# Attention projections of the second batch element woven between the heads of the first, and an FFN loop turned by one tile

## The chip, the cores and the metric

One Trainium2 chip, 8 NeuronCores, the same program on each with its own two batch elements (2 x 2048 tokens of 1024). The metric is device microseconds of the slowest core, the median of several executions.

## The reference, cut to what matters

```python
x = L0_attn_query                                   # (16, 2048, 1024) f32
xn = _layernorm(x);  s = L0_attn(xn, ...)           # 16 heads, softmax over the head dimension
x = x + s * silu(L0_ffn(xn, w_gate, w_up, w_down))  # fp4-quantised input, weights and hidden layer
xn = _layernorm(x)
q, k, v = proj(Wq, bq), proj(Wk, bk), proj(Wv, bv)  # 16 heads of 64
s = chunked causal attention(q, k, v) @ Wo.T + bo
out = x + s * silu(xn @ sign(weight).T)
```

## The kernel before

Each core runs its 4096 tokens as 32 tiles of 128 through stages that follow each other: `emit_p0`, `emit_p1a`, `emit_p1b_gate`, `emit_p1b_up`, `emit_p1b_down`, `emit_p2a`, `emit_p2b`, `emit_p3`. There is no scheduler. A recorder (`Prog`) keeps operations in the order in which Python emits them, gives each engine its own in that order, and sets a semaphore wait wherever two operations overlap in a buffer. So an engine (or a DMA queue) that waits holds back all that was emitted behind it. SBUF scratch is four pools cut up by column offsets anew in each stage, so buffers of different stages that lie at the same offsets are ordered against each other too.

- `emit_p1b_up` (908), FFN up and quantisation of the hidden layer: per tile j, SP loads the transposed input (8 DMA transposes, two buffers) and the gate (`h`, two buffers); 6 groups of 8 matmuls go to PSUM banks 0 and 1 in turn, each followed by a VectorE multiply into `h`; then `fp4_quant_multi` (381) on two halves: VectorE and ScalarE steps, six GpSimd adds and multiplies, two last VectorE multiplies.
- `emit_p1b_down` (950): per tile 22 transposes of the quantised hidden layer, 44 matmuls. Its weight comes by 22 transposes (`load_wT`, 624) into the SBUF columns that the up weight held.
- `emit_p2a` (983): every second step i a LayerNorm over two tiles (`ln_tile2`, 650; all on VectorE but one square root), stored to DRAM; four steps later, per tile, 8 transposes and q, then k: 8 groups (`oc`) of 8 matmuls of 128 columns, each evacuated by one VectorE add. q and k of a tile share one SBUF buffer `qkb`: k's first evacuation waits until q's store has landed. PSUM: q takes bank `oc%4`, k `(oc+2)%4`.
- `emit_p2b` (1038): v and the second FFN, 4 groups of 8 matmuls of 512 columns per tile, banks 2 to 5.
- `emit_p3` (1084): per batch element 17 steps n, each `stage_load_norms(n)` (q/k/v loads; squares, f32 matmuls against a column of ones, square roots), `stage_jloop(n-1)` (40 score and 40 output matmuls with an exp between) and `stage_norm_evac(n-1)` (row sums, Ln, Exp, broadcast by 4 f32 matmuls `lb`, 4 multiplies `on`). After the 16 heads the output projection: 16 tiles of 16 matmuls, 6 VectorE operations and a store each. Then the second element.
- `load_l1_weight` (633) loads one 1024 x 1024 weight in 8 chunks through two f32 buffers at the start of `fpool` and converts each on VectorE (on ScalarE for WfT). `wA` and `wB` hold two weights at a time.

```python
    for bloc in range(B_PER_CORE):
        for n in range(NH + 1):
            ...
        for tl in range(NT_B):
```

Of the kernel before, what the change touches and what calls it, by code (L numbers as in the profile page):

```python
# [21 lines left out]
B_PER_CORE = 2  # L22
# [8 lines left out]
NH = 16  # L31
# [382 lines left out]
def build_prog(debug_taps=()):  # L414
# [55 lines left out]
    sb["bv_bc"] = P.sbuf("bv_bc", 128, D, F32)  # L470
    sb["attnT"] = P.sbuf("attnT", 128, B_PER_CORE * NH * HD, BF16)
    sb["wpool"] = P.sbuf("wpool", 128, 22528, BF16)
    sb["apool"] = P.sbuf("apool", 128, 18688, BF16)
    sb["fpool"] = P.sbuf("fpool", 128, 20480, F32)
    sb["bpool"] = P.sbuf("bpool", 128, 12288, BF16)

    pb = [P.psum(f"pb{i}", 128, 512) for i in range(8)]

# [429 lines left out]
def emit_p1b_up(ctx, wuT):  # L908
    P, sc, sb, pb = ctx["P"], ctx["sc"], ctx["sb"], ctx["pb"]
    f = Alloc(sb["fpool"])  # L910
    h = [f.take(I_FFN) for _ in range(2)]
    HB = I_FFN // 2
    qtmpd = [dict(w=None, A=f.take(HB), B=f.take(HB), C=f.take(HB),
                  D=f.take(HB), bm=f.take(HB // 16), rs=f.take(HB // 16))
             for _ in range(2)]
    bb = Alloc(sb["bpool"])
    xqT = [bb.take(D) for _ in range(2)]
    hqd = [bb.take(I_FFN) for _ in range(2)]
    nsub = (I_FFN + 511) // 512
    for j in range(NT):  # L920
        bj = j % 2
        xT = xqT[bj]
        ht = h[bj]
        hqb = hqd[bj]
        for ec in range(EC):
            dmat(P, "sync", xT.sub(0, 128, 128 * ec, 128 * (ec + 1)),
                 sc["xq"][128 * j:128 * (j + 1), 128 * ec:128 * (ec + 1)],
                 tag=f"p1u.xT{j}.{ec}")
        dma(P, "sync", ht, sc_x_tile(sc["gate_s"], j), tag=f"p1u.g{j}")
        for si in range(nsub):  # L930
            i0 = 512 * si
            nw = min(512, I_FFN - i0)
            pv = pb[si % 2][0:128, 0:nw]
            for ec in range(EC):
                mm(P, pv, xT.sub(0, 128, 128 * ec, 128 * (ec + 1)),
                   wuT.sub(0, 128, I_FFN * ec + i0, I_FFN * ec + i0 + nw),
                   start=(ec == 0), stop=(ec == EC - 1), tag=f"p1u.mm{j}.{si}.{ec}")
            tt(P, ht.sub(0, 128, i0, i0 + nw), ht.sub(0, 128, i0, i0 + nw),
               pv, ALU.mult, tag=f"p1u.h{j}.{si}")
        jobs = []  # L940
        for hf in range(2):
            t = dict(qtmpd[hf])
            t["w"] = ht.sub(0, 128, HB * hf, HB * (hf + 1))
            jobs.append((hqb.sub(0, 128, HB * hf, HB * (hf + 1)),
                         ht.sub(0, 128, HB * hf, HB * (hf + 1)), t))
        fp4_quant_multi(P, jobs, tag=f"p1u.q{j}")
        dma(P, "gpsimd", sc_x_tile(sc["hq"], j), hqb, tag=f"p1u.st{j}")


def emit_p1b_down(ctx, wdT):  # L950
    P, io, sc, sb, pb = ctx["P"], ctx["io"], ctx["sc"], ctx["sb"], ctx["pb"]
# [28 lines left out]
        dma(P, "gpsimd", sc_x_tile(sc["x1"], j), g, tag=f"p1d.st{j}")  # L980


def emit_p2a(ctx, WqTs, WkTs):
    P, sc, sb, pb = ctx["P"], ctx["sc"], ctx["sb"], ctx["pb"]
    f = Alloc(sb["fpool"])
    x1t2 = [f.take(2 * D) for _ in range(2)]
# [4 lines left out]
    xT = [bb.take(D) for _ in range(2)]  # L991
    qkd = [bb.take(D) for _ in range(2)]
    lag = 4
    for i in range(NT + lag):
        if i < NT and i % 2 == 0:
            i2 = i // 2
            b = i2 % 2
            x2 = x1t2[b]
            dma(P, "sync", x2, sc["x1"][256 * i2:256 * (i2 + 1), 0:D],
                tag=f"p2.x{i2}",  # L1000
                src_fn=lambda ap: ap.rearrange("(a p) c -> p a c", p=128))
            fs = Alloc(sb["fpool"]); fs.off = smalls
# [35 lines left out]
def emit_p2b(ctx, WvTs, WfTs):  # L1038
# [45 lines left out]
def emit_p3(ctx, WoTs):  # L1084
# [24 lines left out]
    def stage_load_norms(bloc, n):  # L1109
# [72 lines left out]
    def stage_norm_evac(bloc, n):  # L1182
# [3 lines left out]
        act(P, rl, rl, AF.Ln, tag=f"p3.rln{bloc}.{n}")  # L1186
        act(P, rl, rl, AF.Exp, scale=-1.0, tag=f"p3.rlx{bloc}.{n}")
        for q4 in range(4):
            pv = pb[1][0:64, 0:512]
            mm(P, pv, sb["ones_row"][0:1, 0:64],  # L1190
               rl.sub(0, 1, 512 * q4, 512 * (q4 + 1)), True, True,
               tag=f"p3.lb{bloc}.{n}.{q4}")
# [12 lines left out]
                View(opair.buf, 0, 128, opair.c0, opair.c1),  # L1205
                tag=f"p3.ost{bloc}.{oc}")

    for bloc in range(B_PER_CORE):
        for n in range(NH + 1):
            if n < NH:  # L1210
                stage_load_norms(bloc, n)
            if n >= 1:
                stage_jloop(bloc, n - 1)
                stage_norm_evac(bloc, n - 1)
        for tl in range(NT_B):
            jt = bloc * NT_B + tl
            bj = tl % 2
            ot = obt[bj]
# [10 lines left out]
            for half in range(2):  # L1229
                pv = pb[half][0:128, 0:512]  # L1230
                for oc in range(EC):
# [106 lines left out]
```

How the kernel before makes its waits and increments, by code:

```python
            def run(eng):  # L222
                wm = {}
                if n_pre and ename != "sync" and "sync" in dpool:
                    for i in range(n_pre):
                        eng.wait_ge(dpool["sync"][i % RSEM_Q["sync"]], 16)
                        wm[("dq", "sync", i % RSEM_Q["sync"])] = 16
                for o in per_engine[ename]:
                    for p in o.wait_edges:
                        if p.is_dma:
                            key, val = dma_key_val(p, consumer=True)
                            sem = dpool[p.engine][key[2]]
                        else:
                            key = "e_" + p.engine
                            val = p.inc_count
                            sem = sems[key]
                        if wm.get(key, 0) >= val:
                            continue
                        eng.wait_ge(sem, val)
                        wm[key] = val
                    if o.is_dma:
                        key, val = dma_key_val(o, consumer=False)
                        if val > 0 and wm.get(key, 0) < val:
                            eng.wait_ge(dpool[o.engine][key[2]], val)
                            wm[key] = val
                    instr = o.fn(eng)
                    if o.is_dma:
# [7 lines left out]
                            n_r = (cnt - 1 - r) // R + 1 if r < cnt else 0  # L255
                            if n_r > 0:
                                eng.wait_ge(dpool[q][r], 16 * n_r)
```

## Time and profile before

| | us |
|---|---|
| median of 2 runs | 10068.2 (10067.6 to 10068.8) |
| the profiled execution | 10056.3 |
| its span, slowest core | 10054.4 |
| spans of the 8 cores | 10028.4 to 10054.4 |
| `emit_p1b_up` | about 3136 to 4831 |
| `emit_p1b_down` | about 4816 to 5787 |
| `emit_p2a`, with its weights | about 5775 to 6449 |
| `emit_p2b`, with its weights | about 6449 to 6849 |
| heads of element 0, output projection, heads of element 1, output projection | from 6879, 8348, 8463, 9932 |

Stages are told apart by the first and last DMA of their tensors. Within a stage the timeline gives the rhythm: the distance between two equal rows is the period, and the idle time in brackets with its releaser says which wait ends last. PEclk is the granted TensorE clock as a share of 2.4 GHz; 0.50 is the lower of its two levels, 1.2 GHz.

### The profile page before, as it was taken

How to read it: one execution, taken by the hardware profiler on the slowest of the kernel's cores; microseconds unless marked ns; L12 is line 12 of the kernel's file. 1: busy time of each engine (PE TensorE's matmuls, PEld its weight loads, DVE VectorE, ACT ScalarE, POOL GpSimd, SP SyncE). 2: the span in 40 equal slices, each digit the busy share in tenths (PEclk: the TensorE clock that was granted, in tenths of full speed). 3: DMA queues.
4: the chain of work that ended last, by engine and by line, in shares of the span. 5: the costliest groups of instructions: out<-in, count | busy, mean ns of one | idle time of the engine just before them, and what ended most of it. 6: DMA issues, size and time to landing. Idle time of an engine off the chain costs nothing.

```text
span 10054.4 us, 77418 instructions; the slowest of 8 cores (10028.4 to 10054.4 us)
## 1 busy us (share of the span) xinstructions
PE 4504.1 (45%) x17654; PEld 1617.8 (16%) x17838; DVE 3965.9 (39%) x5097; ACT 2288.9 (23%) x3335; POOL 1867.7 (19%) x908
## 2 busy tenths in 40 slices
PE   0222223553244122222455535575666665666566
PEld 0111102331111011100111135431110011111011
DVE  4566525436542555555100055312222224222323
ACT  2222223333221222112000000011333331333332
POOL 2222204316432444444100001110000000000000
PEclk8665656787667666656666667786555556555556
DMA  3111113242223111111322232332000004000003
GB/s 110 47 53 48 42 52 101 93 122 102 83 85 108 46 49 47 45 47 40 86 80 76 80 107 83 95 96 50 14 12 9 14 9 126 12 12 11 12 14 119
DMA packets 680255, 612.04 MB, mean 61 GB/s; under 512 B 577532, under 2 KB 578172, under 8 KB 670598
## 3 DMA queue, kind: packets, MB, share of 16 engines
q1 hardware_dynamic: 622662, 369.29, 14.2%
q0 software_dynamic: 57152, 237.80, 6.6%
q8 instruction: 164, 2.69, 0.1%
q14 instruction: 277, 2.27, 0.1%
HBM read 269.87 MB, written 237.76 MB: 50 GB/s over the span
## 4 chain that ended last, share of the span: by engine, by line
PE 27%; DVE 23%; issue 20%; SPq 10%; ACT 8%; DMA 7%; POOL 4%; DVEq 1%; ACTq 0%; POOLq 0%
PE pb L354 27%; SPq L278 10%; ACT fpool L319 5%; DVE fpool L292 4%; POOL fpool L303 4%; DVE fpool L333 4%; DVE fpool L343 3%; DVE fpool L303 3%; DVE bpool L375 3%; DVE fpool L375 3%; ACT apool L319 2%; DVE fpool L291 1%; DMA qf<-bpool 1%; DVE apool L303 1%; DMA bpool<-xn_bf 1%
## 5 line engine op out<-in xcount | busy, mean ns | idle before, releaser
L354 PE MATMUL pb<-wpool,bpool 128*128 128x512 bf16 (+1 forms) x6868 | 1977.9, 438 | 2602.4 <-DVE fpool L303 1258.3
L319 ACT ACTIVATE fpool<-fpool 128x1408 f32<-128x1408 f32 (+7 forms) x913 | 1077.0, 1223 | 3629.5 <-DVE fpool L375 2086.7
L303 POOL TENSOR_TENSOR fpool<-fpool 128x1408 f32<-128x1408 f32 (+2 forms) x420 | 1546.9, 3703 | 1554.6 <-DVE fpool L291 1548.0
L354 PEld LDWEIGHTS pb<-wpool,bpool 128*128 128x128 bf16 x7040 | 756.3, 109 | 3800.4 <-issue 3335.1
L354 PE MATMUL pb<-apool 128*65 128x512 bf16 (+7 forms) x2560 | 1088.8, 558 | 363.8 <-DVE apool L303 282.9
L292 DVE TENSOR_SCALAR fpool<-fpool 128x1408 f32<-128x1408 f32 (+7 forms) x1108 | 876.4, 830 | 140.2 <-ACT fpool L319 118.4
L375 DVE TENSOR_TENSOR bpool<-fpool 128x1024 bf16<-128x1024 f32 (+2 forms) x204 | 429.0, 2123 | 1046.8 <-POOL fpool L303 1012.2
L319 ACT ACTIVATE apool<-pb 128x512 bf16<-128x512 f32 (+3 forms) x1280 | 668.6, 533 | 655.1 <-PE pb L354 645.4
L354 PE MATMUL pb<-bpool,wpool 128*128 128x128 bf16 x6144 | 487.1, 245 | 668.6 <-DVE bpool L291 251.7
L343 DVE COPY fpool<-pb 1x512 f32<-1x512 f32 (+1 forms) x512 | 341.3, 680 | 954.5 <-PE pb L354 953.5
L354 PE MATMUL pb<-fpool,ones_col 64*1 64x512 f32 x512 | 476.5, 1031 | 500.0 <-DVE fpool L303 318.5
L333 DVE TENSOR_REDUCE fpool<-fpool 128x88 f32<-128x1408 f32 (+5 forms) x302 | 515.8, 1722 | 407.2 <-ACT fpool L319 304.8
L303 DVE TENSOR_TENSOR fpool<-fpool 128x512 f32<-128x512 f32 (+2 forms) x352 | 260.6, 741 | 886.7 <-DMA fpool<-s_tm 800.6
L354 PEld LDWEIGHTS pb<-bpool,wpool 128*128 128x128 bf16 x6144 | 443.3, 111 | 717.6 <-issue 699.7
L271 POOL DMA_DIRECT2D obsc<-apool x16 | 8.5, 533 | 2958.7 <-DVE apool L303 2958.7
L303 DVE TENSOR_TENSOR apool<-apool,tri_sb 128x128 bf16<-128x128 bf16 x512 | 115.2, 225 | 1078.0 <-ACT apool L319 859.2
L319 ACT ACTIVATE fpool<-pb 128x512 f32<-128x512 f32 x320 | 181.4, 573 | 1491.4 <-PE pb L354 1491.4
L354 PEld LDWEIGHTS pb<-apool 128*65 128x65 bf16 (+1 forms) x2560 | 241.3, 131 | 1259.9 <-issue 1247.6
L354 PE MATMUL pb<-bpool 128*64 128x64 bf16 x512 | 33.0, 240 | 886.0 <-DVE bpool L375 886.0
L303 DVE TENSOR_TENSOR fpool<-fpool,pb 128x512 f32<-128x512 f32 (+1 forms) x256 | 164.0, 650 | 589.1 <-PE pb L354 377.9
L354 PE MATMUL pb<-fpool,ones_row 1*64 1x512 f32 x256 | 247.6, 1068 | 290.3 <-ACT fpool L319 199.9
L375 DVE TENSOR_TENSOR fpool<-fpool 128x2048 f32<-128x2048 f32 (+3 forms) x206 | 362.5, 1782 | 7.0 <-DVE fpool L333 0.2
(67 smaller groups left out, 2029.8 us busy)
## 6 DMA issues: line engine op xcount, KB each, us to landing
gate_s<-fpool POOLq DMA_DIRECT2D x32, 1408.0 KB, 5.8
fpool<-gate_s SPq DMA_DIRECT2D x32, 1408.0 KB, 6.0
hq<-bpool POOLq DMA_DIRECT2D x32, 704.0 KB, 3.4
fpool<-x_in SPq DMA_DIRECT2D x16, 1024.0 KB, 5.9
xn_tm<-fpool POOLq DMA_DIRECT2D x16, 1024.0 KB, 5.2
xn_bf<-bpool POOLq DMA_DIRECT2D x32, 512.0 KB, 4.0
bpool<-xn_bf SPq DMA_TRANSPOSE x1024, 2.3
fpool<-xn_tm SPq DMA_DIRECT2D x32, 512.0 KB, 3.5
```

Of the source, the lines that this page charges most:

```text
L271: return e.dma_start(out=dap, in_=sap)
L278: return e.dma_start_transpose(_d.ap, _s.ap)
L291: return e.tensor_scalar(_d.ap, _s.ap, k1, None, _o0, **kw)
L292: return e.tensor_scalar(_d.ap, _s.ap, k1, k2, _o0, _o1, **kw)
L303: return e.tensor_tensor(dap, aap, bap, _op)
L319: return e.activation(_d.ap, _s.ap, _f, **kw)
L333: return e.tensor_reduce(_d.ap, sap, AX.X, _op, **kw)
L343: return e.tensor_copy(_d.ap, _s.ap)
L354: return e.matmul(_o.ap, _l.ap, _r.ap, start=_st, stop=_sp)
L375: return e.tensor_tensor(dap, sap, map_, _op)
```

## The change

1. `emit_p1b_up`: the loop body is split; tile j's matmuls and multiplies are emitted before the quantisation of tile j-1.
2. `emit_p2a` and `emit_p2b` take a range of tiles and run once per batch element; `emit_p2a` uses PSUM banks 0 and 1 alone, `emit_p2b` too; in `emit_p3` the norms move to bank 2 and `lb` to bank 3, both shared with the scores.
3. Order: projections of element 0; Wo (now in `bpool`); then the 17 head steps of element 0, put into a list from which `drain_side` (820) emits one ahead of each step of `emit_p2a` for element 1, whose weights Wq and Wk are loaded a second time; then `emit_p2b` for element 1 with Wv and Wf loaded a second time (no head step is left by then); then the head steps of element 1, one output-projection tile of element 0 behind each of the first 16; last the output projection of element 1.

```diff
-    sb["apool"] = P.sbuf("apool", 128, 18688, BF16)
+    sb["apool"] = P.sbuf("apool", 128, 18560, BF16)
-    sb["bpool"] = P.sbuf("bpool", 128, 12288, BF16)
+    sb["bpool"] = P.sbuf("bpool", 128, 14336, BF16)
...
+    for j in range(NT + 1):
+        if j < NT:
+            stage_mm(j)
+        if j >= 1:
+            stage_quant(j - 1)
...
-def emit_p2a(ctx, WqTs, WkTs):
+def emit_p2a(ctx, WqTs, WkTs, t0=0, t1=NT, drain=0):
...
-    for i in range(NT + lag):
-        if i < NT and i % 2 == 0:
+    for i in range(t0, t1 + lag):
+        if drain:
+            drain_side(ctx, drain)
+        if i < t1 and i % 2 == 0:
...
-                pv = pb[(oc + (0 if nm == "q" else 2)) % 4][0:128, 0:128]
+                pv = pb[oc % 2][0:128, 0:128]
...
+    def head_iter(bloc, n):
+        if n < NH:
+            stage_load_norms(bloc, n)
+        if n >= 1:
+            stage_jloop(bloc, n - 1)
+            stage_norm_evac(bloc, n - 1)
...
+        load_l1_weight(ctx, wA, "WqT", scale=0.125, tag="l1q")
+        load_l1_weight(ctx, wB, "WkT", tag="l1k")
+        emit_p2a(ctx, wA, wB, 0, NT // 2)
+        load_l1_weight(ctx, wA, "WvT", tag="l1v0")
+        load_l1_weight(ctx, wB, "WfT", sign=True, tag="l1f0")
+        emit_p2b(ctx, wA, wB, 0, NT // 2)
+        wO = View(ctx["sb"]["bpool"], 0, 128, 6144, 6144 + EC * D)
+        load_l1_weight(ctx, wO, "WoT", tag="l1o")
+        emit_p3(ctx, wO)
+        ctx["p3"]["queue_heads"](0)
+        load_l1_weight(ctx, wA, "WqT", scale=0.125, tag="l1q1")
+        load_l1_weight(ctx, wB, "WkT", tag="l1k1")
+        emit_p2a(ctx, wA, wB, NT // 2, NT, drain=1)
+        load_l1_weight(ctx, wA, "WvT", tag="l1v1")
+        load_l1_weight(ctx, wB, "WfT", sign=True, tag="l1f1")
+        emit_p2b(ctx, wA, wB, NT // 2, NT, drain=1)
+        drain_side(ctx, 99)
+        ctx["p3"]["queue_outproj"](0)
+        ctx["p3"]["run_heads"](1, drain=1)
+        drain_side(ctx, 99)
+        ctx["p3"]["outproj"](1)
```

The end of `emit_p1b_up` on VectorE (L303 with `pb` multiplies a tile's matmul groups into `h`, L333 begins a quantisation, L375 into `bpool` ends it), before:

```order
L375 TENSOR_TENSOR bpool<-fpool 128x1408 x2
L303 TENSOR_TENSOR fpool<-fpool,pb 128x512 x5
L303 TENSOR_TENSOR fpool<-fpool,pb 128x256
L333 TENSOR_REDUCE fpool<-fpool 128x88 x2
L292 TENSOR_SCALAR fpool<-fpool 128x88 x2
```

and after, where the multiplies of the last tile stand one whole quantisation earlier:

```order
L303 TENSOR_TENSOR fpool<-fpool,pb 128x512 x5
L303 TENSOR_TENSOR fpool<-fpool,pb 128x256
L333 TENSOR_REDUCE fpool<-fpool 128x88 x2
L292 TENSOR_SCALAR fpool<-fpool 128x88 x2
L348 RECIPROCAL fpool<-fpool 128x88 x2
L375 TENSOR_TENSOR fpool<-fpool 128x1408 x2
L292 TENSOR_SCALAR fpool<-fpool 128x1408 x8
L291 TENSOR_SCALAR fpool<-fpool 128x1408 x2
L292 TENSOR_SCALAR fpool<-fpool 128x1408 x4
L291 TENSOR_SCALAR fpool<-fpool 128x1408 x2
L375 TENSOR_TENSOR bpool<-fpool 128x1408 x2
L333 TENSOR_REDUCE fpool<-fpool 128x88 x2
```

Each quantisation stands whole between two tiles' multiplies, as before; it now belongs to the tile before. At the end two quantisations follow each other without multiplies between.

The passage from one head step of element 0 to the next on VectorE (64x512 into `apool` is `on`, 64x2048 the first square of the next norms), before:

```order
L343 COPY fpool<-pb 64x512 x4
L303 TENSOR_TENSOR apool<-pb,fpool 64x512 x4
L303 TENSOR_TENSOR fpool<-apool 64x2048
L343 COPY fpool<-pb 1x512 x4
L303 TENSOR_TENSOR fpool<-apool 64x2048
```

and after, at an even step i of `emit_p2a` (at an odd one only the row of 16 evacuations is added):

```order
L303 TENSOR_TENSOR apool<-pb,fpool 64x512 x4
L333 TENSOR_REDUCE fpool<-fpool 128x2
L303 TENSOR_TENSOR fpool<-fpool 128x2048
L333 TENSOR_REDUCE fpool<-fpool 128x2
L291 TENSOR_SCALAR fpool<-fpool 128x2
L303 TENSOR_TENSOR fpool<-fpool 128x2
L292 TENSOR_SCALAR fpool<-fpool 128x2
L303 TENSOR_TENSOR fpool<-fpool 128x2
L348 RECIPROCAL fpool<-fpool 128x2
L375 TENSOR_TENSOR fpool<-fpool 128x2048 x2
L291 TENSOR_SCALAR bpool<-pb,bias_pp 128x128 x16
L303 TENSOR_TENSOR fpool<-apool 64x2048
```

The LayerNorm and the 16 evacuations stand between the end of a head and the start of the next one's norms.

SP's queue at the same place (64x2048 and 128x16x64 are a head's q, k and v), before:

```order
L271 DMA apool<-qf 64x2048
L271 DMA apool<-kf 64x2048
L271 DMA apool<-vsc 128x16x64
L271 DMA apool<-qf 64x2048
L271 DMA apool<-kf 64x2048
```

and after:

```order
L271 DMA apool<-qf 64x2048
L271 DMA apool<-kf 64x2048
L271 DMA apool<-vsc 128x16x64
L271 DMA fpool<-x 128x2x1024
L278 DMA_TRANSPOSE bpool<-xn_bf 128x128 x8
L271 DMA apool<-qf 64x2048
```

The input of a LayerNorm and the 8 transposes of a tile stand ahead of the next head's loads.

## Rows read from the trace of the kernel before

**Rows 1.** Windows: emit_p2a, inner loop, output projection, next norms (PE/PEld/DVE/ACT/POOL busy, PEclk, DMA, GB/s)

```profile
5830.00:6430.00 600.00, 315.83 (x3928) 292.59 (x3929) 346.56 (x648) 35.09 (x33) 65.08 (x77) 0.76 0.30 83
...
7307.00:7352.00 45.00, 33.50 (x80) 7.43 (x79) 8.83 (x19) 23.87 (x42) 0.00 (x0) 0.50 0.00 0
8351.00:8462.00 111.00, 70.18 (x250) 26.34 (x256) 64.27 (x95) 0.00 (x0) 7.98 (x15) 0.85 0.93 266
8462.80:8497.00 34.20, 14.89 (x16) 0.88 (x16) 14.60 (x14) 5.10 (x3) 0.53 (x1) 0.50 0.20 36
```

**Rows 2.** Timeline, one head to the next: start, us, engine, line, operation [idle <-releaser]

```profile
7278.57 2.48 DVE L303 TENSOR_TENSOR apool<-pb,fpool 64x512 bf16<-64x512 f32 x4
7281.08 2.28 DVE L303 TENSOR_TENSOR fpool<-apool 64x2048 f32<-64x2048 bf16 x1
...
7372.85 2.27 DVE L303 TENSOR_TENSOR fpool<-apool 64x2048 f32<-64x2048 bf16 x1
```

**Rows 3.** Timeline of emit_p1b_up, VectorE, the end of a quantisation

```profile
4090.18 5.95 DVE L375 TENSOR_TENSOR bpool<-fpool 128x1408 bf16<-128x1408 f32 x2 [15.60 <-POOL fpool L303]
```

**Rows 4.** Timeline from emit_p1b_up to emit_p1b_down; last row: SP's waits, 4730 to 4820

```profile
4787.59 3.14 DVE L333 TENSOR_REDUCE fpool<-fpool 128x88 f32<-128x1408 f32 x2
...
4816.11 29.21 SPq L278 DMA_TRANSPOSE bpool<-hq  x22
...
4824.51 6.02 DVE L375 TENSOR_TENSOR bpool<-fpool 128x1408 bf16<-128x1408 f32 x2 [15.53 <-POOL fpool L303]
...
4846.69 29.23 SPq L278 DMA_TRANSPOSE bpool<-hq  x22
...
SPq L239 <- PE pb L354: 82.6, 5, 40.9
```

**Rows 5.** Timeline, weight loads: Wq's and Wk's last conversions, emit_p2a's end, emit_p2b's start

```profile
5807.24 0.69 DVE L291 TENSOR_SCALAR wpool<-fpool 128x1024 bf16<-128x1024 f32 x1 [2.43 <-DMA fpool<-WqT]
...
5829.27 0.69 DVE L343 CAST wpool<-fpool 128x1024 bf16<-128x1024 f32 x1 [2.02 <-DMA fpool<-WkT]
...
6448.19 0.35 DVE L291 TENSOR_SCALAR bpool<-pb,bias_pp 128x128 bf16<-128x128 f32 x1 [0.17 <-DVE bpool L291]
...
6488.09 1.76 PE L354 MATMUL pb<-wpool,bpool 128*128 128x512 bf16 x3 [40.08 <-ACT wpool L319]
```

**Rows 6.** Timeline of emit_p2a, VectorE: a LayerNorm, q and k of two tiles, the next LayerNorm

```profile
6052.74 2.28 DVE L333 TENSOR_REDUCE fpool<-fpool 128x2 f32<-128x2048 f32 x1
...
6065.35 1.12 DVE L291 TENSOR_SCALAR bpool<-pb,bias_pp 128x128 bf16<-128x128 f32 x4
...
6067.82 0.35 DVE L291 TENSOR_SCALAR bpool<-pb,bias_pp 128x128 bf16<-128x128 f32 x1 [0.50 <-PE pb L354]
...
6073.99 2.90 DVE L291 TENSOR_SCALAR bpool<-pb,bias_pp 128x128 bf16<-128x128 f32 x8 [4.15 <-DMA qf<-bpool]
...
6090.91 2.28 DVE L333 TENSOR_REDUCE fpool<-fpool 128x2 f32<-128x2048 f32 x1
```

**Rows 7.** Timeline of emit_p2a, a LayerNorm's square root: the first LayerNorm, and a later one

```profile
5842.62 1.28 ACT L319 ACT_TABLE_LOAD   x1 [59.72 <-DVE fpool L303]
...
5844.22 0.17 DVE L348 RECIPROCAL fpool<-fpool 128x2 f32<-128x2 f32 x1 [1.68 <-ACT fpool L319]
...
6098.86 0.17 DVE L348 RECIPROCAL fpool<-fpool 128x2 f32<-128x2 f32 x1 [0.40 <-ACT fpool L319]
```

**Rows 8.** Output projection: timeline from the last head to the next; last row: groups by line

```profile
8345.02 2.48 DVE L303 TENSOR_TENSOR apool<-pb,fpool 64x512 bf16<-64x512 f32 x4
...
8398.27 1.89 PE L354 MATMUL pb<-wpool,apool 128*128 128x512 bf16 x8 [2.96 <-DVE fpool L303]
...
8462.86 2.28 DVE L303 TENSOR_TENSOR fpool<-apool 64x2048 f32<-64x2048 bf16 x1
...
L303 DVE TENSOR_TENSOR fpool<-pb,bo_bc 128x512 f32<-128x512 f32 x64 | 44.1, 689 | 84.2 <-DMA out<-fpool 57.1 <-PE pb L354 27.1
```

**Rows 9.** Timeline of emit_p2a, SP: the 8 transposes of a tile

```profile
6114.09 10.69 SPq L278 DMA_TRANSPOSE bpool<-xn_bf  x8
```

More of the change, by code:

```diff
@@ L919, in emit_p1b_up, with stage_mm @@
     nsub = (I_FFN + 511) // 512
-    for j in range(NT):
+    def stage_mm(j):
         bj = j % 2
@@ L939, in emit_p1b_up, with stage_quant @@
                pv, ALU.mult, tag=f"p1u.h{j}.{si}")
+    def stage_quant(j):
+        bj = j % 2
+        ht = h[bj]
+        hqb = hqd[bj]
         jobs = []
@@ L1008, in emit_p2a @@
         j = i - lag
-        if j < 0:
+        if j < t0:
             continue
@@ L1035, in emit_p2a, with emit_p2b @@
                 src_fn=lambda ap: ap.rearrange("p (o c) -> p o c", c=128))
-def emit_p2b(ctx, WvTs, WfTs):
+def emit_p2b(ctx, WvTs, WfTs, t0=0, t1=NT, drain=0):
     P, sc, sb, pb = ctx["P"], ctx["sc"], ctx["sb"], ctx["pb"]
@@ L1044, in emit_p2b @@
     vbd = [bb.take(D) for _ in range(2)]
-    for j in range(NT):
+    for j in range(t0, t1):
+        if drain:
+            drain_side(ctx, drain)
         bj = j % 2
@@ L1056, in emit_p2b @@
         for half in range(2):
-            pv = pb[2 + half][0:128, 0:512]
+            pv = pb[half][0:128, 0:512]
             for ec in range(EC):
@@ L1073, in emit_p2b @@
         for half in range(2):
-            pv = pb[4 + half][0:128, 0:512]
+            pv = pb[half][0:128, 0:512]
             for ec in range(EC):
@@ L1124, in stage_load_norms @@
         for si in range(nsub):
-            pv = pb[0][0:1, 0:512]
+            pv = pb[2][0:1, 0:512]
             mm(P, pv, sb["ones_col"][0:64, 0:1],
@@ L1133, in stage_load_norms @@
         for si in range(nsub):
-            pv = pb[0][0:1, 0:512]
+            pv = pb[2][0:1, 0:512]
             mm(P, pv, sb["ones_col"][0:64, 0:1],
@@ L1188, in stage_norm_evac @@
         for q4 in range(4):
-            pv = pb[1][0:64, 0:512]
+            pv = pb[3][0:64, 0:512]
             mm(P, pv, sb["ones_row"][0:1, 0:64],
@@ L1206, in stage_norm_evac, with queue_heads, run_heads, outproj @@
                 tag=f"p3.ost{bloc}.{oc}")
-    for bloc in range(B_PER_CORE):
-        for n in range(NH + 1):
[L1210 to L1214, printed above, removed]
+    def head_iter(bloc, n):
[4 more added lines that the diff above has]
+            stage_norm_evac(bloc, n - 1)
+    def queue_heads(bloc):
+        for n in range(NH + 1):
+            ctx["side"].append(lambda _b=bloc, _n=n: head_iter(_b, _n))
+    def run_heads(bloc, drain=0):
+        for n in range(NH + 1):
+            head_iter(bloc, n)
+            if drain:
+                drain_side(ctx, drain)
+    def outproj(bloc):
         for tl in range(NT_B):
+            outproj_tile(bloc, tl)
+    def outproj_tile(bloc, tl):
             jt = bloc * NT_B + tl
@@ L1243, in emit_p3, with queue_outproj @@
             dma(P, "gpsimd", sc_x_tile(io["out"], jt), s1, tag=f"p3.out{jt}")
+    def queue_outproj(bloc):
+        for tl in range(NT_B):
+            ctx["side"].append(lambda _b=bloc, _t=tl: outproj_tile(_b, _t))
+    ctx["p3"] = dict(queue_heads=queue_heads, run_heads=run_heads,
+                     outproj=outproj, queue_outproj=queue_outproj)
 def build_full(debug_taps=(), upto=99):
@@ L1283, in build_full @@
         emit_p1b_down(ctx, wBig)
-    if upto >= 5:
+    if upto >= 5 and upto < 6:
         load_l1_weight(ctx, wA, "WqT", scale=0.125, tag="l1q")
@@ L1287, in build_full @@
         emit_p2a(ctx, wA, wB)
-        load_l1_weight(ctx, wA, "WvT", tag="l1v")
-        load_l1_weight(ctx, wB, "WfT", sign=True, tag="l1f")
-        emit_p2b(ctx, wA, wB)
+        load_l1_weight(ctx, wC, "WvT", tag="l1v")
+        load_l1_weight(ctx, wD, "WfT", sign=True, tag="l1f")
+        emit_p2b(ctx, wC, wD)
     if upto >= 6:
-        load_l1_weight(ctx, wA, "WoT", tag="l1o")
-        emit_p3(ctx, wA)
+        load_l1_weight(ctx, wA, "WqT", scale=0.125, tag="l1q")
[19 more added lines that the diff above has]
+        ctx["p3"]["outproj"](1)
     return ctx
```

1 line of the change is left out of this document (removed).

## The prediction

> **What bounds the kernel now.** I read the time by stages, then the windows, then the timeline of one period of each stage that the change touches. The heads fill some 2940 us. In their inner loop TensorE is busy 33.5 of 45 us at a granted clock of 0.50, ScalarE 23.9, VectorE 8.8 [rows 1]. The reader is to see there that no engine is full: a head is a chain. From the first square of one head's norms to the next one's are 7372.85 - 7281.08 = 91.8 us, and the square starts where the last `on` multiply ends, without a gap [rows 2]. So what the change puts between two heads on VectorE lengthens the chain, unless it falls into a wait. `emit_p1b_up` is a chain as well: at the end of a quantisation VectorE stands 15.6 us until GpSimd has added and multiplied [rows 3]. `emit_p1b_down` goes at the pace of SP's queue: 22 transposes take 29.2 us and follow each other [rows 4]. `emit_p2a` goes at VectorE's: LayerNorm, evacuations, and twice per tile pair a wait for a store of q [rows 6].
>
> **The change part by part.**
>
> *Loop of `emit_p1b_up`, 0.* The two VectorE rows that wait for GpSimd still end each quantisation, and the next tile's multiplies stand behind them, as before; the 15.6 us are not filled. 32 quantisations and 32 blocks of multiplies follow each other on one engine in either order. The gate of tile j+2 is still loaded when quantisation j has read its buffer, and is now needed right behind that quantisation instead of a tile later; that read ends before GpSimd's work, which leaves it over 15.6 us. Half a microsecond per tile either way is my bound: -16 to +16.
>
> *Passage to `emit_p1b_down`, -30.* SP waited 82.6 us for matmuls of the up stage while it loaded the down weight, so that this weight was ready at 4816.1 only [rows 4]. Now the last tile's matmuls are done before the last two quantisations, not before one. One without multiplies takes 4787.6 to 4830.5, 43 us; so the weight's 22 transposes, some 29 us if they cost what a tile's 22 do, run beside the last but one, and tile 0's 29 us mostly beside the last. Tile 1's transposes then begin near 4810 plus 3 us for the later start of the first quantisation, but the last six of them wait for the last store of the hidden layer, at about 4837. They end near 4846 instead of 4846.7 + 29.2 = 4875.9. The stage is at SP's pace from there. Bounds -40 and 0.
>
> *Second load of Wq, Wk, Wv, Wf, +85.* One chunk is converted every (5829.27 - 5807.24) / 8 = 2.75 us when the loads stream [rows 5]: 16 chunks, 44 us, with nothing beside them, since all of the heads is emitted behind them. Between the last evacuation of `emit_p2a`, 6448.5, and the first matmul of `emit_p2b` lie 39.6 us [rows 5]; this now comes twice, +40. Bounds 70 (VectorE's memsets, 7 us, and the first loads lie beside the stream) and 95.
>
> *Two PSUM banks instead of four, element 0, +16.* Behind the LayerNorm four groups stand ready and are evacuated in 1.12 us, behind the store wait eight in 2.90; a group that is not ready costs 0.35 + 0.50 = 0.85 us [rows 6]. Two fewer ready groups cost 2 x (0.85 - 0.28) = 1.1 us per half at most; TensorE hides it where it streams. 32 halves: 0 to +36. I take half a microsecond.
>
> *`emit_p2a` of element 1 between heads, +35.* Before, a pair of tiles takes 6090.91 - 6052.74 = 38.2 us, of which the LayerNorm 12.6 and each tile 12.8 [rows 6]. All of it was on VectorE's chain already; it moves, it does not vanish. 13 tiles now stand behind a head. TensorE is strict in order too: it can run two groups ahead beside `on`, then it waits. So q costs 0.6 for these, 0.5 of start and six groups at 0.85, later 0.5: about 5.1; the store 4.2; k about 4.5; with its last evacuation some 14.5 us, +1.8 per tile, 23 in all. If the clock stays at 0.50 for all of it: 6 x 0.85 twice, 17.2, +57. The LayerNorm's square root now comes behind an Exp, so it needs a table load: 1.68 us of waiting instead of 0.40 [rows 7], 8 x 1.28 = 10. SP's order costs nothing: x and the transposes go out while an inner loop runs, 40 us ahead of their use. If TensorE comes out of a tile at the higher clock, a head's first f32 matmuls get cheaper: -1 us per tile. Bounds -10 and +90.
>
> The Trainium skill ("ScalarE: Activation LUTs", "What ACT_TABLE_LOAD costs") adds a drain to the load and has 2.66 us for a switch of tables; by that the square roots would cost 21 us. The trace disagrees: its load is 1.28 us and the wait grows by just that [rows 7].
>
> *Output projection of element 0 between heads, -23.* From the last `on` (8347.5) to the next norms (8462.86) lie 115.4 us [rows 8], 7.2 per tile at a DMA share of 0.93 [rows 1]. Beside a head its loads and stores are hidden. What stays is VectorE: six operations of 0.69 us [rows 8], 4.1 us with nothing to wait for; but 8 matmuls take 1.89 us at the higher clock [rows 8] and twice that at 0.50, so the second half is late: 5.8 us per tile, 16 x 5.8 = 93. Bounds -45 (4.4 per tile) and 0.
>
> *No cost:* `emit_p2b` on two banks (every bank is emptied one group before it is needed again) and the norms' and `lb`'s new banks (the first score waits 0.9 us longer for a bank, but its exp waits for ScalarE anyway).
>
> Sum: 0 - 30 + 85 + 16 + 35 - 23 = +83. The profiled execution took 10056.3, so 10139; the median of runs stands 11.9 above it, hence 10151, +0.8%. With every term at its end: -41 to +232.
>
> **The rivals.**
>
> *Not slower.* The weights' second loads lie partly beside other work and the tiles cost what they did: 70 - 30 - 23 - 10 = +7, about 10075. For it: SP is far ahead of VectorE at the end of each stage. Against: chunks land into two buffers, and each waits for the conversion before [rows 5].
>
> *Real overlap, faster.* The tiles run in the heads' waits: two times 12.8 us per pair and the output projection vanish: 101 + 0 - 30 - 205 - 115 = -249, 9820. For it: TensorE and VectorE stand idle in much of each head. Against: the order shown with the change, every engine gets a tile only behind a whole head.
>
> *The heads' clock rises, faster.* The Trainium skill ("TensorE: Matmul & The Clock Gate", "Part 1: The HAM clock gate") says that idleness throttles TensorE and activity releases it; by that rule dense tiles between heads would lift the heads. As a mechanism here: matmuls at 2.4 GHz halve the 33.5 busy us of an inner loop, ScalarE's 23.9 become its bound, some 15 us per head, 29 heads, -435, with the sum 9716. Against, in rows: the output projection has 0.85, the norms right behind it 0.50, and each inner loop stands behind such norms [rows 1]. By that rule the norms themselves throttle it again; the trace agrees with this half.
>
> *SP held back, slower by over 2%.* x of a LayerNorm goes into scratch that a head's squares and sums use. If it were released only after the inner loop, the tile's 8 transposes and the next head's loads would stand behind it in the queue, and each tile would show its 10.7 us [rows 9] and a load. 13 x (10.7 + 4) = +191 on top of the sum: 10342. It decides where x is issued later than the end of the inner loop. Against: the last reader of those columns is done before the inner loop starts.
>
> **How the numbers follow.** The forecast, 10151, has 0.72; not slower 0.14; overlap 0.03; clock 0.03; SP 0.08. Not all terms go to one end: 10040 to 10250 holds the first two and leaves the rest out. 2% is about what a measurement of this kernel tells from no change: 9867 and 10270. Faster takes the overlap and the clock, 0.06; slower takes SP's 0.08 less a part that stays below, 0.07; within 2% is 0.87.
>
> **What would show it.** Right: `emit_p1b_up` keeps its 53 us per tile (1695 us over 32 tiles); the second tile of `emit_p1b_down` begins its transposes near 4812; two more weight stretches of some 44 and 40 us with TensorE idle; heads of element 0 with a tile at about 92 + 14.5 us, with a LayerNorm as well about 120; heads of element 1 about 97.6; PEclk 0.50 in every inner loop. Wrong: a tile that adds under 8 us (overlap), an inner loop under 35 us (clock), transposes issued behind the end of an inner loop (SP), or an up period that moved by more than a microsecond.

## The result

The changed kernel takes 10177.93 us (median of 7 runs, 10168.76 to 10207.05), the kernel before beside it 10062.95 (6 runs): ratio 1.0121, 95% interval 1.0107 to 1.0135. The forecast was 10151 and no change beyond 2%; the time lies inside its range, and the sum of +83 came out as +115. A second comparison, with the experiments, gave 1.0109 (1.0093 to 1.0124).

Windows of the changed kernel, slowest core (columns as in [rows 1]): `emit_p2a` of element 0; two heads with a LayerNorm and two tiles between them; an inner loop, 45 us as in [rows 1]; the heads of element 1 with the output projection of element 0.

```profile
5816.00:6172.00 356.00, 186.16 (x2048) 163.33 (x2048) 182.14 (x338) 18.19 (x17) 33.29 (x39) 0.73 0.26 72
7119.00:7348.00 229.00, 138.48 (x464) 42.67 (x464) 74.34 (x126) 64.32 (x94) 4.84 (x6) 0.54 0.10 23
7283.30:7328.30 45.00, 34.10 (x80) 7.40 (x80) 9.21 (x21) 24.02 (x42) 0.00 (x0) 0.50 0.11 31
8515.00:10060.00 1545.00, 990.23 (x1920) 184.68 (x1920) 479.02 (x752) 495.08 (x734) 12.79 (x24) 0.53 0.12 30
```

Beside [rows 1]: the clock in the inner loop stays at 0.50, with TensorE busy 34.1 of 45 us where it was 33.5. `emit_p2a` of sixteen tiles fills 354 us of its window, from the first LayerNorm to the last eviction (an eviction, or evacuation, is VectorE's read of a PSUM bank); the 32 tiles before took 613.5, a half of them 307.

VectorE in one cut between two heads. It answers to [rows 6], which show the same work before:

```profile
7119.10 2.29 DVE L333 TENSOR_REDUCE fpool<-fpool 128x2 f32<-128x2048 f32 x1
...
7128.44 0.17 DVE L348 RECIPROCAL fpool<-fpool 128x2 f32<-128x2 f32 x1 [1.79 <-ACT fpool L319]
...
7134.72 0.35 DVE L291 TENSOR_SCALAR bpool<-pb,bias_pp 128x128 bf16<-128x128 f32 x1 [1.01 <-PE pb L354]
7135.57 0.35 DVE L291 TENSOR_SCALAR bpool<-pb,bias_pp 128x128 bf16<-128x128 f32 x1 [0.50 <-PE pb L354]
...
7143.37 0.61 DVE L291 TENSOR_SCALAR bpool<-pb,bias_pp 128x128 bf16<-128x128 f32 x2 [4.03 <-DMA qf<-bpool]
...
7149.57 2.27 DVE L303 TENSOR_TENSOR fpool<-apool 64x2048 f32<-64x2048 bf16 x1
```

The LayerNorm takes 14.0 us (7133.10 - 7119.10), the tile 16.5: it ends where the next head's first square starts, and nothing of it lies beside the head. The reader should look at the row at 7143.37: after the wait for q's store *two* evictions stand ready, where [rows 6] have eight in one run of 2.90 us. Here k's evictions run to 7149.57, 6.2 us. TensorE does not stand still in them. Windows of q's and of k's evictions in this cut, and last of the eight evictions of [rows 6] in the kernel before:

```profile
7133.50:7140.00 6.50, 6.24 (x64) 6.04 (x64) 2.31 (x7) 1.75 (x1) 0.77 (x2) 0.60 0.22 83
7143.80:7149.60 5.80, 5.26 (x48) 5.04 (x48) 2.23 (x8) 0.00 (x0) 0.00 (x0) 0.55 0.00 0
...
6074.00:6077.00 3.00, 2.24 (x35) 2.07 (x35) 2.52 (x8) 0.00 (x0) 0.00 (x0) 1.00 0.02 5
```

In the cut TensorE is busy 11.5 of 12.3 us at a granted clock of 0.60 and 0.55; in the eight evictions before it had 1.00. So VectorE's waits of 0.50 us are for groups that TensorE is still at.

The stores that end two heads each (GpSimd, [idle <-releaser]) give the period:

```profile
7119.79 0.56 POOL L271 DMA_DIRECT2D obsc<-apool  x1 [90.97 <-DVE apool L303]
...
7348.57 0.56 POOL L271 DMA_DIRECT2D obsc<-apool  x1 [90.65 <-DVE apool L303]
```

That is 228.8 us where two heads alone take 183.5 ([rows 2], twice): 45.3 for a LayerNorm and two tiles.

The weight stretch in front of `emit_p2b` of element 1, VectorE: the last eviction of k, the last conversion of Wv, the first eviction of v.

```profile
8289.02 0.35 DVE L291 TENSOR_SCALAR bpool<-pb,bias_pp 128x128 bf16<-128x128 f32 x1 [0.50 <-PE pb L354]
...
8306.92 0.69 DVE L343 CAST wpool<-fpool 128x1024 bf16<-128x1024 f32 x1 [1.96 <-DMA fpool<-WvT]
...
8337.43 0.69 DVE L303 TENSOR_TENSOR bpool<-pb,bv_bc 128x512 bf16<-128x512 f32 x1 [29.82 <-DMA bpool<-xn_bf]
```

SP's queue in the same stretch shows why the wait at 8337.43 ends with a transpose and not with a weight:

```profile
8267.73 35.18 SPq L271 DMA_DIRECT2D fpool<-WvT  x8
8305.05 19.92 SPq L271 DMA_DIRECT2D fpool<-WfT  x8
8325.02 15.14 SPq L278 DMA_TRANSPOSE bpool<-xn_bf  x12
```

Two more rows are from the start of element 1's heads: a wait the forecast did not have, and the first evictions of a projection tile.

```profile
8515.89 2.28 DVE L303 TENSOR_TENSOR fpool<-apool 64x2048 f32<-64x2048 bf16 x1 [7.54 <-DMA g<-fpool]
...
8550.05 0.69 DVE L303 TENSOR_TENSOR fpool<-pb,bo_bc 128x512 f32<-128x512 f32 x1
...
8554.45 2.28 DVE L303 TENSOR_TENSOR fpool<-apool 64x2048 f32<-64x2048 bf16 x1
```

Scratch `q2` of the heads lies on columns from which `emit_p2b` still stores its gate: 7.54 us. This output tile takes 8554.45 - 8550.05 = 4.4 us and waits for nothing, neither a matmul nor a load; over all sixteen the mean is about 4.7.

### The profile page after: what moved, and what is told of

Its sections match the earlier page's. It is cut to its first block, busy times and chain, and to the rows that moved or that the text cites. A ratio compares the mean times of both kernels' runs of the same rounds, so it can differ in the third digit from the quotient of the medians.

```text
span 10182.3 us, 77439 instructions; the slowest of 8 cores (10147.1 to 10182.3 us)
## 1 busy us (share of the span) xinstructions
PE 4617.4 (45%) x17838; PEld 1672.2 (16%) x17838; DVE 3988.4 (39%) x5121; ACT 2298.7 (23%) x3344; POOL 1868.1 (18%) x908
## 3 DMA queue, kind: packets, MB, share of 16 engines
q1 hardware_dynamic: 627270, 386.07, 14.5%
## 4 chain that ended last, share of the span: by engine, by line
PE 28%; DVE 23%; issue 20%; SPq 9%; ACT 8%; DMA 7%; POOL 4%; DVEq 1%; ACTq 0%; POOLq 0%
PE pb L354 28%; SPq L278 9%; ACT fpool L319 5%; DVE fpool L333 4%; DVE fpool L292 4%; POOL fpool L303 4%; DVE fpool L303 3%; DVE fpool L343 3%; DVE bpool L375 3%; DVE fpool L375 3%; ACT apool L319 2%; DVE fpool L291 1%; DMA qf<-bpool 1%; DVE apool L303 1%; DMA bpool<-xn_bf 1%
## 5 line engine op out<-in xcount | busy, mean ns | idle before, releaser
L354 PE MATMUL pb<-wpool,bpool 128*128 128x512 bf16 (+1 forms) x7040 | 2023.5, 440 | 2578.6 <-DVE fpool L303 1214.7
L303 POOL TENSOR_TENSOR fpool<-fpool 128x1408 f32<-128x1408 f32 (+2 forms) x420 | 1546.8, 3703 | 1553.6 <-DVE fpool L291 1547.0
L354 PE MATMUL pb<-bpool,wpool 128*128 128x128 bf16 x6144 | 551.2, 261 | 714.3 <-DVE bpool L291 302.6
L375 DVE TENSOR_TENSOR bpool<-fpool 128x1024 bf16<-128x1024 f32 (+2 forms) x204 | 428.5, 2120 | 1047.3 <-POOL fpool L303 1012.7
L333 DVE TENSOR_REDUCE fpool<-fpool 128x88 f32<-128x1408 f32 (+5 forms) x302 | 515.8, 1722 | 403.3 <-ACT fpool L319 303.9
L354 PEld LDWEIGHTS pb<-bpool,wpool 128*128 128x128 bf16 x6144 | 491.1, 119 | 799.0 <-issue 779.7
L303 DVE TENSOR_TENSOR fpool<-fpool 128x512 f32<-128x512 f32 (+2 forms) x352 | 260.5, 740 | 850.6 <-DMA fpool<-s_tm 766.0
L303 DVE TENSOR_TENSOR apool<-apool,tri_sb 128x128 bf16<-128x128 bf16 x512 | 115.1, 225 | 1074.1 <-ACT apool L319 846.4
L303 DVE TENSOR_TENSOR fpool<-fpool,pb 128x512 f32<-128x512 f32 (+1 forms) x256 | 164.0, 650 | 610.0 <-PE pb L354 398.1
L375 DVE TENSOR_TENSOR fpool<-fpool 128x2048 f32<-128x2048 f32 (+3 forms) x206 | 362.5, 1781 | 7.2 <-issue 0.2
L291 DVE TENSOR_SCALAR fpool<-fpool 128x1408 f32<-128x1408 f32 (+5 forms) x408 | 269.5, 682 | 187.9 <-ACT fpool L319 173.6
```

Source lines behind the costliest of these rows:

```text
L291: return e.tensor_scalar(_d.ap, _s.ap, k1, None, _o0, **kw)
L303: return e.tensor_tensor(dap, aap, bap, _op)
L333: return e.tensor_reduce(_d.ap, sap, AX.X, _op, **kw)
L354: return e.matmul(_o.ap, _l.ap, _r.ap, start=_st, stop=_sp)
L375: return e.tensor_tensor(dap, sap, map_, _op)
```

## Experiments

Differences below are against the kernel before, as (ratio - 1) x the median of before beside it, with the 95% interval as ±; the changed kernel stands at +115 and, in the later comparison, +110. Each group of experiments ran on another chip, beside the kernel before; where two of them are subtracted, both intervals count.

**Four banks again** in the changed kernel's `emit_p2a`:

```
-                pv = pb[oc % 2][0:128, 0:128]
+                pv = pb[(oc + (0 if nm == "q" else 2)) % 4][0:128, 0:128]
```

> Only edit to the changed kernel: the projections of the queries and keys of both batch elements (emit_p2a) rotate over the four PSUM banks of the kernel before instead of two. The changed kernel stands at +115 us over the kernel before. Theory T (each pair of tiles takes 44.5 us on two banks where it took 38.1 on four, and this is the term that was sized too small; what stands between the heads pays it as well): the stores of the keys of element 0 are 38 us apart for each pair of tiles, two heads with one normalization and two tiles take about 222 instead of 228.8 us, and the kernel takes 16 pairs x 6.4 = 80 to 100 us less, +15 to +35 over the kernel before. Rival R (the extra time comes from cutting the work between the heads, and banks cost the 16 us forecast for element 0): pair of element 0 near 42 us, kernel +85 to +115. Risk to T: two of the four banks are also those of the heads' scores and norms, so a tile between heads may wait for them; then element 0 gains and element 1 does not, +65.

Ratio 1.0008 (0.9999 to 1.0017), +8 ± 9: this one line gives back 102 of 110 us (107 of 115), a little more than the 80 to 100 expected. Two of GpSimd's stores of k with four pairs of tiles between them, in this kernel:

```profile
5906.81 0.89 POOL L271 DMA_DIRECT2D kf<-bpool  x1 [7.87 <-DVE bpool L291]
...
6060.43 0.89 POOL L271 DMA_DIRECT2D kf<-bpool  x1 [6.13 <-DVE bpool L291]
```

and in the changed kernel:

```profile
5918.05 0.89 POOL L271 DMA_DIRECT2D kf<-bpool  x1 [8.85 <-DVE bpool L291]
...
6095.50 0.89 POOL L271 DMA_DIRECT2D kf<-bpool  x1 [9.47 <-DVE bpool L291]
```

(6060.43 - 5906.81) / 4 = 38.4 us for a pair against 44.4. Between heads the period of two heads falls from 228.7 to 220.7 (stores of `obsc`, mean of five), 8 us for a pair of tiles where element 0 gains 6: the scores' use of banks 2 and 3 does not show as a cost.

**Two banks in the kernel before**, the same line the other way round, nothing else:

> Only edit to the kernel before: emit_p2a rotates over two PSUM banks instead of four. T: 16 pairs of tiles x 6.4 us = +85 to +100 us over the kernel before, the key stores 44.5 us apart. R (the forecast's term for one element, 16 us, taken twice): +32 us or less, stores about 40 us apart.

Ratio 1.0085 (1.0073 to 1.0098), +86 ± 13, as theory T had it. The forecast's 16 us for one element would have made 32. The cost needs no interleaving. VectorE's waits for a group of `emit_p2a` (us in all, times, longest), in the kernel before and here:

```profile
DVE bpool L291 <- PE pb L354: 87.8, 176, 1.1
...
DVE bpool L291 <- PE pb L354: 189.8, 382, 1.1
```

A wait is 0.50 us in both, and there are 206 more of them: 102 us. Of the eight groups of a half tile VectorE waits for 2.75 on the mean with four banks and for 6.0 with two.

**Half of the reload left out** (the two `load_l1_weight` calls `l1v1` and `l1f1` go):

> The changed kernel without the second load of the value and gate weights: element 1's values and gates are projected with the query and key weights that are still in place, so the load of 8 MB from DRAM with its casts is left out and nothing else. T (the loads run with every other engine idle, 40 us for this pair of weights): 40 us less than the changed kernel, +75 over the kernel before (+65 to +85). R (the loads are partly hidden behind the last heads' tail): 15 us less at most, +100 or more.

Ratio 1.0057 (1.0044 to 1.0071), +57 ± 14, some 55 less than the changed kernel where 40 were expected; T is right and too small. From the last eviction of k to the first of v lie 2.3 us here (8283.08 to 8285.36) instead of 48.4. The loads hold more than themselves: with them in SP's queue the first tile's eight transposes wait behind the last load, about 10 us more. That makes 46 of the 55; the rest is within the interval.

**The order of `emit_p1b_up` put back:**

```
-    for j in range(NT + 1):
-        if j < NT:
-            stage_mm(j)
-        if j >= 1:
-            stage_quant(j - 1)
+    for j in range(NT):
+        stage_mm(j)
+        stage_quant(j)
```

> The changed kernel with the order of emit_p1b_up put back (matmuls and quantization of a tile together). T (the turned order only moves the last quantization beside the transposes of the down weights on SP's queue: 33 us of passage; in the loop it changes nothing): 33 us more than the changed kernel, +148 over the kernel before, the loop at 53 us for each tile. R1 (the passage is taken back later): within 10 us of the changed kernel, +105 to +125. R2 (the loop itself had gained and something else lost): +170 or more.

Ratio 1.0136 (1.0122 to 1.0149), +137 ± 13, 22 to 27 more than the changed kernel. By time alone R1 is not far off; the trace decides. SP's transposes of the third tile of `emit_p1b_down` start 4887.17 - 4839.03 = 48.1 us behind the last store of `hq` here, and 4839.48 - 4825.54 = 13.9 in the changed kernel: 34 us of passage, and it stays won to the end of that stage, which goes at SP's pace.

**The heads of element 0 in one piece**, in front of `emit_p2a` of element 1:

```
-        emit_p2a(ctx, wA, wB, NT // 2, NT, drain=1)
+        drain_side(ctx, 99)
+        emit_p2a(ctx, wA, wB, NT // 2, NT)
```

> The changed kernel with the sixteen heads of element 0 run in one piece ahead of the second load of the query and key weights, so that nothing of element 1 stands between them; all else as in the changed kernel (two banks, reload, output projection of element 0 between the heads of element 1). T (a tile between two heads runs after them and hides nothing; a pair of tiles costs 45.3 us between heads and 44.5 alone): the same as the changed kernel within 20 us, +95 to +135 over the kernel before, the heads of element 0 at 91.8 us each in one piece. R (interleaving hides part of the projections behind the heads' dependency waits, and the extra banks and loads only covered this up): 50 us or more above the changed kernel, +165 or more. R2 (cutting in costs more than it seems, tables and cold starts): 30 us or more below it, +85 or less.

Beside it the changed kernel itself:

> The changed kernel itself beside the other runs on the same chip, so that they are compared with it and not across chips: +115 over the kernel before (+100 to +130).

1.0101 (1.0084 to 1.0118), +102 ± 17, against 1.0109, +110 ± 16. Wq and Wk are still loaded ahead of the heads, other than the expectation says; only the tiles moved behind them. R falls. By time R2 lies at the edge of the interval (8 less, some 23 either way); in the trace two heads take 183.5 us and a pair of tiles 44.3, so the 45.3 between heads are 1 us more a pair than in one piece. Interleaving the projections with the heads is worth next to nothing either way.

**The projection of element 0 in one piece** in the changed kernel (`outproj(0)`, then `run_heads(1)` without drain):

> The changed kernel with the output projection of element 0 put back in one piece, ahead of the heads of element 1. T (the tile between two heads finds its loads already there, 4.5 us instead of 7.2): 43 us more than the changed kernel, +150 to +165 over the kernel before. R (the gain in the trace is noise of where the clock stands): within 15 us of the changed kernel, +95 to +125.

Ratio 1.0131 (1.0112 to 1.015), +132 ± 19: 17 to 22 more than the changed kernel, between T's 43 and R's nothing; the interval, +113 to +151, reaches into both ranges, so the time does not decide. In the traces the piece adds 94.6 us ahead of element 1's second head and takes 63.4 off the rest of its heads, net 31. Part of what is missing is at the start: here the piece follows `emit_p2b`, and the wait of 7.54 us is gone. The rest was not followed up.

**The gaining parts alone.** Projections once for all 32 tiles with four banks and one load, heads of element 0 in one piece, turned `emit_p1b_up`, output projection of element 0 between the heads of element 1:

```
         emit_p2a(ctx, wA, wB)
...
         emit_p2b(ctx, wA, wB)
...
+        ctx["p3"]["run_heads"](0)
+        ctx["p3"]["queue_outproj"](0)
+        ctx["p3"]["run_heads"](1, drain=1)
```

> Built from the two parts of the change that the traces show as gains: the turned order of emit_p1b_up, and the output projection of element 0 between the heads of element 1. The projections run once for all 32 tiles, with the four banks and the single load of the kernel before, and the heads of element 0 run in one piece. T: -33 (passage) and -43 (16 tiles at 4.5 us less each) against the kernel before, -76 (-50 to -95). R (the output projection between heads is cheap only because the changed kernel had its weights and tables arranged otherwise): -33, -20 to -45.

Ratio 0.992 (0.9905 to 0.9934), -81 ± 15, as T had it: passage and output projection together are worth 81 us.

**A buffer for k of its own** on top of that:

```
-    qkd = [bb.take(D) for _ in range(2)]
+    qkd = [bb.take(D) for _ in range(4)]
...
+            qkb = qkd[2 * bj + bcol]
```

> The kernel of the run before, with a buffer of its own for the keys in emit_p2a, so that the first eviction of the keys no longer waits some 4 us in each of 32 tiles for the store of the queries to have read the shared buffer. T (that wait is on the path: VectorE and TensorE both stand still in it): up to 32 x 4 = 128 us less, with some of it taken by TensorE, which had worked ahead on free banks: 90 to 125 less, -165 to -200 against the kernel before, a pair of tiles at 31 us instead of 38. R (the transposes of the next tile, 10.7 us each on SP's queue, or the store take over): 40 us less or nothing, the pair at 36 us or more.

Ratio 0.9802 (0.9787 to 0.9818), -199 ± 16. The wait of [rows 6] at 6073.99 is gone, and a pair takes 30.7 us (stores of k, mean over 7 pairs), 38 before. VectorE, last evictions of a pair and its LayerNorm, in this kernel:

```profile
6062.47 3.03 DVE L291 TENSOR_SCALAR bpool<-pb,bias_pp 128x128 bf16<-128x128 f32 x7 [0.17 <-PE pb L354]
6065.98 3.41 DVE L291 TENSOR_SCALAR bpool<-pb,bias_pp 128x128 bf16<-128x128 f32 x8 [0.48 <-PE pb L354]
6069.31 2.27 DVE L333 TENSOR_REDUCE fpool<-fpool 128x2 f32<-128x2048 f32 x1
```

**The output projection inside the heads' waits**, on top of that: two of its matmuls behind each norm matmul.

```
             pv = pb[2][0:1, 0:512]
...
+            for _ in range(2):
+                if mms:
+                    mms.pop(0)()
             copy(P, ssq.sub(0, 1, 512 * si, 512 * (si + 1)), pv,
```

> The kernel with its own key buffer (-199 us against the kernel before), with the output projection of element 0 cut smaller: of tile n-1 two matmuls stand behind each of the eight norm matmuls of head n, where TensorE waits 0.93 us for VectorE's copy each time, the three VectorE operations of the first half behind copies of the key norms, those of the second half in the inner loop. T (work between heads hides nothing because every head is one chain from loads to store; work inside the chain's waits hides all of it): 15 tiles x 4.5 us = 68 less, 40 to 75 less, -240 to -275 against the kernel before. R (two matmuls take as long as the wait or longer at the low clock, and the copies and sums meet on VectorE): within 15 us of the kernel it starts from, -185 to -215.

Ratio 0.9737 (0.9719 to 0.9754), -265 ± 18, 66 less than without (some 24 either way). Two heads with two tiles inside take 183.4 us, as two heads alone: the tiles cost nothing. What the change wanted is to be had, inside a head's chain and not between two.

**Two banks for the norms and broadcasts** (without the step before):

```
-            pv = pb[2][0:1, 0:512]
+            pv = pb[2 + si % 2][0:1, 0:512]
...
-            pv = pb[3][0:64, 0:512]
+            pv = pb[2 + q4 % 2][0:64, 0:512]
```

> The kernel with its own key buffer (-199 us), with the four norm matmuls of the queries, of the keys and the four broadcasts of 1/sum alternating between two PSUM banks, where each stood on one bank and TensorE waited 0.93 us for the copy out of it before the next matmul. It is the mis-sized term seen from the other side: how many banks a row of matmul and eviction rotates over sets whether the two engines take turns. T: 9 waits of 0.93 us go in each of 32 heads, 8.4 x 32 = 268 less, 200 to 300 less, -400 to -500 against the kernel before. R (the copies are the slower partner once they overlap, or the second bank is still held by the scores of the head before): 100 us less at most, -300 or more.

Ratio 0.9483 (0.9461 to 0.9505), -520 ± 22, 321 less (some 27 either way): T, beyond its range. VectorE's copies of a head's norms with one bank (the kernel it starts from), 2.79 us apart:

```profile
8864.80 0.68 DVE L343 COPY fpool<-pb 1x512 f32<-1x512 f32 x1 [2.12 <-PE pb L354]
8867.59 0.68 DVE L343 COPY fpool<-pb 1x512 f32<-1x512 f32 x1 [2.12 <-PE pb L354]
```

and with two, 1.71:

```profile
8588.83 0.68 DVE L343 COPY fpool<-pb 1x512 f32<-1x512 f32 x1 [1.03 <-PE pb L354]
8590.54 0.68 DVE L343 COPY fpool<-pb 1x512 f32<-1x512 f32 x1 [1.03 <-PE pb L354]
```

The 0.93 us of TensorE's wait go, and the matmul pair itself comes every 1.71 instead of 1.86: 9 x 1.08 = 9.7 us in each of 32 heads, 311.

**Both:**

> The two last gains together: the norms and the broadcasts over two banks, and the output projection of element 0 inside the heads of element 1. The 0.93 us waits in which its matmuls stood are gone with the second bank, so eight of them now stand behind the norms of the queries, ahead of the square root that the next step waits for, and eight behind the first two score matmuls of the inner loop, where TensorE waits some 6 us for the first exponential and its mask. T (whatever stands in a wait inside the chain is hidden): 40 to 70 less than the two-bank kernel, -560 to -590 against the kernel before. R (with the waits gone the two gains share one source): within 20 us of the two-bank kernel, -500 to -540.

9449.86 us, ratio 0.9386 (0.9373 to 0.9399), -618 ± 13, the fastest here. R falls; 98 less than two banks alone, where T had 40 to 70. The last section shows what came on top.

## Why the prediction was right, and where its sizes were off

The lengths of stages here are of core 0, before and after, read on VectorE.

*Loop of `emit_p1b_up`, 0:* right. From the first gate load to the last store lie 1684.9 us, 1684.5 before.

*Passage, -30:* right, -32 to -35 in the trace; timed, the undone order costs 22 to 27, which agrees within its interval.

*Reload, +85:* right in size, +90: 40 for Wq and Wk and 50 for Wv and Wf. The term left out that SP's queue puts the first tile's transposes behind the loads.

*Two banks, +16 for element 0:* the step that failed. Its cause was named rightly, its size was not. The forecast let the ready groups fall from four to two, which is two more waits in each half tile, 1.1 us at most, and took half a microsecond because TensorE would hide the rest. The second experiment counts 3.2 more waits of 0.50 us in a half, 1.6 us, none of it hidden. The wait for eight ready groups in [rows 6] misled here: they are not ready at once, but TensorE, at a granted clock of 1.00, refills four banks while VectorE empties them. In the second tile of the same pair four stand ready and each further one is waited for:

```profile
6086.27 1.13 DVE L291 TENSOR_SCALAR bpool<-pb,bias_pp 128x128 bf16<-128x128 f32 x4 [4.75 <-DMA qf<-bpool]
6087.89 0.35 DVE L291 TENSOR_SCALAR bpool<-pb,bias_pp 128x128 bf16<-128x128 f32 x1 [0.49 <-PE pb L354]
```

With two banks six of eight are waited for on the mean. How much of that is the head start of two groups, and how much the clock at which TensorE works off the rest, no run here separates. Element 0 takes 356.7 us instead of 306.7, +50.

*`emit_p2a` between heads, +35:* measured +56 (1831.2 us for heads and tiles, less 1468.3 of heads alone and 306.7 for half of the tiles before). The same step: a tile was put at 14.5 us and takes 16.5. The prediction had the other case, 17.2 a tile and +57 with the clock at 0.50 for all of it, and chose against it; the rows show 0.60 and 0.55. What interleaving adds of its own, 45.3 - 44.4 = 0.9 us a pair, is no more than the table load (1.79 us of waiting against 0.40, [rows 7]). So the serial picture held; the table load, the order on SP and the clock in the heads were as forecast, the clock in the tiles was not.

*Output projection, -23:* right in sign, measured -40; a tile costs about 4.7 us, not 5.8. The matmuls were expected to be late at half clock; the row at 8550.05 shows no wait for TensorE, which is done with the tile by the time VectorE comes out of the head.

*No cost:* `emit_p2b` on two banks shows none, its two halves take 7.6 us less than the whole before. For the norms' banks it was right too, but one bank was bad before and after. The wait of 7.7 us at the start of element 1's heads (7.54 on the slowest core) is a term that the forecast did not have.

The parts add up: +106 for the projections of q and k, where the forecast had 51, +90 for the reload, -40 for the output projection, -35 for the passage, the 7.7 and the 7.6 of *no cost* against each other, and -7 outside the change's terms come to the +114.7 by which the two spans differ. The forecast had 55 us too little for q and k. That the total is only 32 off is partly luck: output projection and passage gained 21 more than forecast, and the 7 fell away as well. The upper end of the terms adds up to +237, not +232; nothing hangs on it.

*Real overlap* falls with the heads in one piece (+102), *not slower* with the reload, *the heads' clock* with the 0.50 in the inner loop, *SP held back* with the rows of the cut: no wait in it ends on a load or a transpose.

## What to carry to other kernels

Before giving banks away from a row of matmul and eviction, count in the trace, over many rows, how many groups the evicting engine already waits for: it was 2.75 of eight with four banks and 6.0 with two, where one favourable row had suggested none. Work with one bank is dearer still: the norms' copies came every 2.79 us, with two banks every 1.71. In this kernel work queued between two links of a chain lengthened it by its own time (45.3 us a pair of tiles), and matmuls put into waits inside the chain cost nothing (two heads took 183.4 us with two tiles in them and 183.5 without); look in the trace for a gap of the work's size. A load holds back what stands behind it in its queue: here its price was the load and the first tile's transposes, 50 us instead of 40.

## What was not expected of the hardware

Matmuls put into the heads made them faster than without. In the last kernel two heads with two tiles take 159.6 us (8550.82 to 8710.42, stores of `obsc`), two heads without 163.2. Windows of its slowest core: query norms; the eight projection matmuls and key norms; the wait for the first exponential, with eight more; the first 24 us of the inner loop.

```profile
8550.80:8559.60 8.80, 6.92 (x9) 0.76 (x9) 3.77 (x4) 0.00 (x0) 0.53 (x1) 0.50 0.15 60
8559.60:8568.50 8.90, 7.18 (x19) 1.57 (x19) 7.15 (x9) 3.28 (x3) 0.00 (x0) 0.88 0.00 0
8568.50:8576.00 7.50, 3.92 (x10) 1.29 (x11) 4.99 (x4) 4.19 (x4) 0.00 (x0) 0.73 0.00 0
8576.00:8600.00 24.00, 22.19 (x52) 4.74 (x50) 3.48 (x10) 13.38 (x25) 0.53 (x1) 0.50 0.06 23
```

TensorE's timeline there: the query norms, the projection, the key norms; last the key norms of the two-bank kernel without a projection.

```profile
8552.68 6.98 PE L354 MATMUL pb<-fpool,ones_col 64*1 64x512 f32 x8 [5.76 <-DVE fpool L303]
...
8559.59 2.87 PE L354 MATMUL pb<-wpool,apool 128*128 128x512 bf16 x8
...
8562.79 1.87 PE L354 MATMUL pb<-fpool,ones_col 64*1 64x512 f32 x4 [0.33 <-DVE fpool L303]
...
8595.27 6.98 PE L354 MATMUL pb<-fpool,ones_col 64*1 64x512 f32 x8 [3.13 <-DVE fpool L303]
```

The granted clock goes from 0.50 to 0.88 when the projection follows query norms that ran without a break, and the key norms take 1.87 us for four matmuls instead of two. Two banks alone do not do it: without the projection the eight key norms take 6.98 us, at 0.50. The forecast gave the rise of the clock 0.03, with whole tiles between heads. There it still holds, and it does not rise either where two projection matmuls stand behind each norm matmul on one bank (those stay at 1.86 us a pair): between heads only the first pair of norm matmuls behind a tile is cheaper.

```profile
7380.71 1.52 PE L354 MATMUL pb<-fpool,ones_col 64*1 64x512 f32 x2 [2.87 <-DVE fpool L303]
7383.16 1.86 PE L354 MATMUL pb<-fpool,ones_col 64*1 64x512 f32 x2 [0.93 <-DVE fpool L343]
```

By the Trainium skill ("TensorE: Matmul & The Clock Gate", "Part 1: The HAM clock gate") activity releases the throttle and idleness brings it back; these rows agree. The start of the inner loop, with TensorE busy 22.19 of 24 us, stays at 0.50 all the same; no run here tells why.
